# Rotated rows, stack parts and maximum rows through DRAM in few DMAs

**Profile.** How to read it: one execution, slowest core, us unless ns; L and a number is a source line. 1 busy time by engine, 2 the same in 40 slices (tenths; PEclk the granted TensorE clock), 3 DMA queues, 4 the chain that set the end, 5 groups by cost and what they waited for, 6 DMA issues and landing times.

```text
span 3489.7 us, 36743 instructions
## 1 busy us (share of the span) xinstructions
PE 3009.4 (86%) x12501; PEld 2316.8 (66%) x12501; DVE 1503.5 (43%) x2247; ACT 1245.3 (36%) x1767; POOL 880.0 (25%) x455
## 2 busy tenths in 40 slices
PE   7999999999999996677777767776777799999998
PEld 4788866888888874455555545554554588888887
DVE  4344444422222234656565555656556442222221
ACT  1233322333333322444444444444444322222221
POOL 0010100111111102444444444444445300000000
PEclk9999999999999998888888888888888899999999
DMA  4321223311111123333343434343333321110010
GB/s 173 115 78 39 78 88 103 94 43 48 35 36 44 36 86 109 91 89 106 84 114 83 114 83 114 83 115 83 110 88 89 112 82 39 39 35 30 28 36 27
DMA packets 279036, 268.70 MB, mean 77 GB/s; under 512 B 91920, under 2 KB 174072, under 8 KB 278920
## 3 DMA queue, kind: packets, MB, share of 16 engines
q1 hardware_dynamic: 278920, 267.27, 25.9%
HBM read 161.44 MB, written 38.34 MB: 57 GB/s over the span
## 4 chain that ended last, share of the span: by engine, by line
PE 54%; SPq 27%; issue 6%; DVE 5%; DMA 5%; ACT 2%; POOL 1%; ACTq 0%; DVEq 0%; POOLq 0%
PE psum L1215 17%; PE psum L1217 17%; PE psum L1216 17%; SPq L447 11%; SPq L522 8%; SPq L473 4%; DMA denominators<-denominator_rows 2%; PE psum L1238 2%; SPq L539 1%; DMA work<-inverse_rows 1%; DVE minus_max L925 1%; SPq L431 1%; POOL pe_operands L605 1%; SPq L478 1%; PE psum L1264 1%
## 5 line engine op out<-in xcount | busy, mean ns | idle before, releaser
L1215 PE MATMUL psum<-pe_operands 128*128 128x512 f32 x3200 | 1305.8, 408 | 325.9 <-DVE work L899 195.0
L1216 PE MATMUL psum<-pe_operands 128*128 128x512 f32 x3200 | 1281.3, 400 | 0.0
L1217 PE MATMUL psum<-pe_operands 128*128 128x512 f32 x3200 | 1280.6, 400 | 0.0
L1215 PEld LDWEIGHTS psum<-pe_operands 128*128 128x128 f32 x3200 | 622.2, 194 | 517.1 <-DVE work L899 216.9
L605 POOL TENSOR_TENSOR pe_operands<-work,pe_operands 128x1024 fp32r<-128x1024 f32 x256 | 633.2, 2478 | 677.3 <-ACT pe_operands L1151 676.9
L1217 PEld LDWEIGHTS psum<-pe_operands 128*128 128x128 f32 x3200 | 621.1, 194 | 136.0
L1216 PEld LDWEIGHTS psum<-pe_operands 128*128 128x128 f32 x3200 | 623.1, 195 | 126.0
L844 DVE TENSOR_TENSOR pe_operands<-work,pe_operands 128x512 fp32r<-128x512 f32 x256 | 187.8, 733 | 995.0 <-ACT pe_operands L1101 995.0
L1146 ACT ACTIVATE work<-psum 128x1024 f32<-128x1024 f32 x256 | 261.4, 1021 | 275.9 <-PE psum L1459 259.2
L925 DVE TENSOR_REDUCE minus_max<-psum 128x2 fp32r<-128x1024 f32 x256 | 312.4, 1220 | 102.3 <-PE psum L1446 100.6
L590 POOL TENSOR_TENSOR work<-work 128x512 f32<-128x512 f32 x96 | 127.7, 1352 | 698.6 <-DVE work L873 403.5
(11 more groups left out here) (100 smaller groups left out, 2046.2 us busy)
## 6 DMA issues: line engine op xcount, KB each, us to landing
pe_operands<-rotary_T SPq DMA_DIRECT2D x768, 64.0 KB, 2.0
pe_operands<-qk_weights_split SPq DMA_DIRECT2D x64, 512.0 KB, 3.9
work<-in_x SPq DMA_DIRECT2D x16, 1024.0 KB, 6.4
work<-x_after_a SPq DMA_DIRECT2D x16, 1024.0 KB, 7.0
weight_stage<-in_W SPq DMA_DIRECT2D x64, 256.0 KB, 3.0
work<-work SPq DMA_DIRECT2D x512, 32.0 KB, 1.9
work<-x_after_c SPq DMA_DIRECT2D x16, 1024.0 KB, 6.1
conditioning_weights<-in_Wc SPq DMA_DIRECT2D x6, 2048.0 KB, 11.5
```

What stands on the lines that cost most here:

```text
L1215: pe.matmul(out, xh, wh, start=start, stop=False)
L1216: pe.matmul(out, xh, wl, start=False, stop=False)
L1217: return pe.matmul(out, xl, wh, start=False, stop=stop)
```

**Old kernel.**

| | before |
|---|---|
| measured time, median of 3 | 3495.02 us |
| profiled execution: time, span | 3491.48 us, 3489.7 us |
| busy over the whole span | PE 86%, PEld 66%, DVE 43%, ACT 36%, POOL 25% |
| chain that ended last, by engine | PE 54%, SPq 27%, issue 6%, DVE 5%, DMA 5% |
| chain, SyncE's lines | L447 11%, L522 8%, L473 4%, L539 1%, L431 1%, L478 1% |
| PE clock, first 16 of 40 slices | 9 tenths or more of full speed |
| PE clock, next 16 slices (phase PC) | 8 tenths |
| PE clock, last 8 slices | 9 tenths or more |

**Reference program.**

```python
xn = layer_norm(x, norm1_g, norm1_b) * (1 + scale_msa[:, None, :]) + shift_msa[:, None, :]
q = (xn @ Wq).reshape(B, N, H, D).transpose(0, 2, 1, 3)      # B 8, N 512, H 16, D 32
k = (xn @ Wk).reshape(B, N, H, D).transpose(0, 2, 1, 3)
v = (xn @ Wv).reshape(B, N, H, D).transpose(0, 2, 1, 3)
q = q * cos + rotate_half(q) * sin      # rotate_half: cat(-x[..., 1::2], x[..., ::2])
k = k * cos + rotate_half(k) * sin
attn = softmax(jnp.einsum('bhnd,bhmd->bhnm', q, k) * D ** -0.5)
out = jnp.einsum('bhnm,bhmd->bhnd', attn, v).transpose(0, 2, 1, 3).reshape(B, N, C) @ Wo
x = x + gate_msa[:, None, :] * out
```

**Change tried.** Three kinds of copies within SBUF become a store to DRAM and a load from it, each in few DMAs. For rotated rows two stores and one load replace eight copies of 16 rows per unit. For the stacks one store per unit of both parts of four heads and three loads (one for each copy, four heads at once) replace 24 copies; the stack semaphores count groups, not pairs of heads, and PE waits once per four heads. For a maximum row one store of the transposed tile and one load replace four copies. A head's denominators go from the row of SLD straight to their place in DEN, 128 partitions of four, without the DRAM row between; the inverse rows are broadcast in one DMA and not four. The addition of the rotated rows and the two steps behind it on ACT and DVE come one half-head later.

```diff
 N_UNITS = len(UNIT_TURN)
+STACK_LOADS = [(0, 0, -8), (1, 0, -6), (0, 1, 0), (1, 1, 0), (0, 2, 8), (1, 2, 10), (0, 3, 16), (1, 3, 16)]
 FIRST_HALF, LAST_HALF = -15, NP + 11
...
         gates_d = nc.dram_tensor("gates", (4, B, D), F32, kind="Internal").ap()
-        den_rows, inv_rows = (nc.dram_tensor(x, (2, HG, S), F32, kind="Internal").ap() for x in ("denominator_rows", "inverse_rows"))
+        inv_rows = nc.dram_tensor("inverse_rows", (2, HG, S), F32, kind="Internal").ap()
+        rs_d = nc.dram_tensor("rotated_rows", (2, HG, 2, HD // 2, S), F32, kind="Internal").ap()
+        max_d = nc.dram_tensor("minus_max_rows", (2, P, 32), F32, kind="Internal").ap()
+        stack_d = nc.dram_tensor("stack_parts", (2, 2, HD, HG, 2, S), F32, kind="Internal").ap()
         wqk_d = nc.dram_tensor("qk_weights_split", (P, 2, 2 * KC, B, 64), F32, kind="Internal").ap()
...
-                def stack(w, pair):
-
-                    G, half = pair // 2, pair % 2
-                    slot, rows = 2 * (pair % 4), 64 * half
+                def store_parts(w, G):
+
                     sp.wait_ge(c_ql, 2 * G + w + 1)
-                    since(sp, c_st, 4 * pair - 12)
+                    since(sp, c_stk[w][G % 2], 48 * (G // 2))
+                    sp.dma_start(stack_d[w, G % 2].rearrange("i q a f -> q i (a f)"), NAT[:, 2 * w:2 * w + 2, :].bitcast(F32)).then_inc(c_nst[w], 16)
+
+                def load_stacks(w, G):
+
+                    sp.wait_ge(c_nst[w], 16 * (G + 1))
+                    since(sp, c_st, 8 * G - 8)
+                    base = 18944 + 4096 * (G % 2)
                     for copy in range(3):
                         part = (0, 0, 1)[copy] if w == 0 else (0, 1, 0)[copy]
-                        for x in range(2):
-                            dst = (QT, KT)[w][slot + x][HD * copy:HD * copy + HD]
-                            src = NAT[rows + HD * x:rows + HD * x + HD, 2 * w + part, :]
-                            sp.dma_start(dst.bitcast(F32), src.bitcast(F32)).then_inc(c_stk[w][pair % 4], 16)
+                        dst = R[HD * copy:HD * copy + HD, base:base + 4096].rearrange("i (q w f) -> i q w f", q=HG, w=2)[:, :, w]
+                        sp.dma_start(dst.bitcast(F32), stack_d[w, G % 2, :, :, part]).then_inc(c_stk[w][G % 2], 16)
...
                             sp.wait_ge(c_mt, E + 1)
-                            for s in range(TT):
-                                sp.dma_start(QT[E % 8][96:97, P * s:P * s + P].bitcast(F32), MT[E % 2][s::32]).then_inc(c_row[E % 2], 16)
+                            sp.dma_start(max_d[E % 2], MT[E % 2][:]).then_inc(c_mst, 16)
+                        unit = UNIT_START.get(at - 3)
+                        if unit and unit[0] in "qk":
+                            u = rotary(*unit)
+                            sp.wait_ge(c_rsst, 32 * (u + 1))
+                            since(sp, c_add, u)
+                            sp.dma_start(RP, rs_d[u % 2].rearrange("h o i f -> (h o i) f")).then_inc(c_perm, 16)
+                        for w, g, when in STACK_LOADS:
+                            m, k = (at - when) // HALVES, (at - when) % HALVES
+                            if k == 0 and 0 <= m < B:
+                                load_stacks(w, KC * m + g)
                         E = at // 2 - 2
...
                             G, q = E // HG, E % HG
+                            if q == 0:
+                                since(sp, c_deni, G - 1)
                             sp.wait_ge(c_ocp, E + 1)
-                            sp.dma_start(den_rows[G % 2, q:q + 1, :], SLD[2 * HD:2 * HD + 1, :]).then_inc(c_den[q], 16)
+                            sp.dma_start(DEN[:, G % 2, q], SLD[2 * HD:2 * HD + 1, :]).then_inc(c_den[q], 16)
                         E = at // 2 - 3
...
                             sp.dma_start(inv_rows[G % 2].rearrange("q (p i) -> p q i", i=S // P), DENI[:, G % 2]).then_inc(c_denst, 16)
-                        for w, half, when in ((0, 0, 6), (0, 1, 8), (1, 0, 8), (1, 1, 8)):
-                            if j == when and 0 <= n < B:
-                                stack(w, 2 * (KC * n + 2) + half)
-                        for w, half, when in ((0, 0, 12), (1, 0, 12), (0, 1, 16), (1, 1, 16)):
-                            if j == when and 0 <= n < B:
-                                stack(w, 2 * (KC * n + 3) + half)
-                        for w, half, when in ((0, 0, 22), (0, 1, 24), (1, 0, 24), (1, 1, 24)):
-                            if j == when and n + 1 < B:
-                                stack(w, 2 * KC * (n + 1) + half)
-                        if j == 28 and n + 1 < B:
-                            stack(0, 2 * (KC * (n + 1) + 1))
-                        if j == 30 and n + 1 < B:
-                            stack(1, 2 * (KC * (n + 1) + 1))
-                        if j == 0 and n < B:
-                            for w in range(2):
-                                stack(w, 2 * (KC * n + 1) + 1)
                         if j == 16 and 0 <= n < B - 1:
...
                         if at == NP - 14:
-                            for s_ in c_stk[0] + c_stk[1]:
-                                sp.wait_ge(s_, 96 * NH // 8)
+                            for s_ in c_nst:
+                                sp.wait_ge(s_, 16 * KC * B)
                         if at >= NP - 14 and at < NP - 6:
...
                     else:
+                        E = (at + 1) // 2
+                        if 0 <= E < NH:
+                            sp.wait_ge(c_mst, 16 * (E + 1))
+                            sp.dma_start(QT[E % 8][96:97, :].bitcast(F32), max_d[E % 2].rearrange("(b s) c -> s b c", b=4)[0:TT]).then_inc(c_row[E % 2], 16)
+                        unit = UNIT_START.get(at - 6)
+                        if unit and unit[0] in "qk":
+                            store_parts("qk".index(unit[0]), KC * unit[1] + unit[2])
                         unit = UNIT_START.get(at - 2)
...
                             sp.wait_ge(c_uev, units_done(*unit))
-                            since(sp, c_add, u)
-                            for h in range(HG):
-                                for o in range(2):
-                                    at_o = HD * h + HD // 2 * (1 - o)
-                                    sp.dma_start(RP[at_o:at_o + HD // 2], RS_C[HD * h + o:HD * h + HD:2]).then_inc(c_perm, 16)
+                            since(sp, c_perm, 16 * (u - 1))
+                            for o in range(2):
+                                sp.dma_start(rs_d[u % 2, :, 1 - o], RS_C[o::2]).then_inc(c_rsst, 16)
                             G = u // 2 + 1
...
                                 load_qk_weights(u % 2, G % KC)
-                        E = (at - 5) // 2
-                        if 0 <= E < NH and E % HG == HG - 1:
-                            G = E // HG
-                            for s_ in c_den:
-                                sp.wait_ge(s_, 16 * (G + 1))
-                            since(sp, c_deni, G - 1)
-                            sp.dma_start(DEN[:, G % 2], den_rows[G % 2].rearrange("q (p i) -> p q i", i=S // P)).then_inc(c_dencp, 16)
                         E = (at - 7) // 2
...
                             since(sp, c_on, G)
-                            for r_ in range(HG):
-                                sp.dma_start(RC[HD * r_:HD * r_ + HD], inv_rows[G % 2, r_].partition_broadcast(HD)).then_inc(c_rcld, 16)
+                            sp.dma_start(RC, inv_rows[G % 2].unsqueeze(1).broadcast_to([HG, HD, S])).then_inc(c_rcld, 16)
                         if 1 <= n < B:
...
                         dve.tensor_tensor(RT[u % 2], PS[:, 7, :], COS_T, ALU.mult).then_inc(c_cos, 1)
-                        since(dve, c_perm, 128 * u)
+                        since(dve, c_rsst, 32 * u)
                         dve.tensor_tensor(RS_C, PS[:, 7, :], SIN_T, ALU.mult).then_inc(c_uev, 1)
...
-                    dve.wait_ge(c_perm, 128 * (u + 1))
+                    dve.wait_ge(c_perm, 16 * (u + 1))
                     dve.wait_ge(c_cos, u + 1)
...
                     dve.wait_ge(c_max, 2 * E + 2)
-                    since(dve, c_row[E % 2], 64 * (E // 2))
+                    since(dve, c_mst, 16 * (E - 1))
                     dve.transpose(MT[E % 2][:], MN[E % 2][:].bitcast(F32)).then_inc(c_mt, 1)
...
-                    dve.wait_ge(c_dencp, 16 * (G + 1))
+                    for s_ in c_den:
+                        dve.wait_ge(s_, 16 * (G + 1))
                     since(dve, c_denst, 16 * (G - 1))
...
                 def normalise(G):
-                    dve.wait_ge(c_rcld, 64 * (G + 1))
+                    dve.wait_ge(c_rcld, 16 * (G + 1))
                     dve.wait_ge(c_oadd, HG * (G + 1))
...
                             max_row(E)
-                    unit = UNIT_START.get(at - 3)
+                    unit = UNIT_START.get(at - 4)
                     if unit and unit[0] in "qk":
                         add_rotated(rotary(*unit))
```

(23 more changed lines are left out.)

**After the run.** Run time went up by 6.0%.

The changed kernel takes 3704.47 us (median of 4 runs, 3697.59 to 3712.16) against 3494.03 us for the kernel before (median of 4): 1.0604 times as long (95% interval 1.0591 to 1.0617), 210 us slower. The profiled execution took 3712.16 us, its span is 3710.0 us.

A forecast was written before the change was run, and what follows sets the result against it. SyncE's DMA issuing was taken to bound the rotary attention stage, about 1,396 us; shrinking to 0.70 to 0.86 of that frees 195 to 415 us. Leaning low for added latency, it subtracted 270 us: 3225 us, range 3110 to 3340.

The forecast's parts named there:

- SyncE's issuing sets the time, and the change halves it: Rotary attention stage: about 280 DMAs per sequence become about 130, issuing 165 us against 77 us, of some 174 us.
- The added hops take 2 to 4 us each: Rotary attention stage: maximum rows, rotated rows and stack parts now make two hops, 2 to 4 us each, SyncE waiting.
- Nearly three half-heads cover the two hops of a maximum row: Rotary attention stage: from its scores to its use a maximum row has about 12 us, which covers two hops.
- the bracket of 195 to 415 us: Rotary attention stage shrinks to between 0.70 and 0.86 of 1,396 us, so 195 to 415 us go.
- the five sixths assumed: Rotary attention stage after the change: PE's matmuls fill five sixths of the time, against 72% at the present clock.
- the gain behind the issues: Rotary attention stage: the queue stops being the limit, the engines' own chain takes over, and 195 to 415 us go.
- all added latency: Rotary attention stage: two-hop transfers and SyncE's in-order waiting favour the smaller half of 195 to 415 us; 270 us subtracted.
- The way named for a slower end: Rotary attention stage: in-order waits for DRAM stores hold back maximum rows each half-head; 3% longer, about 3535 us; slower 0.06.

**Why the prediction was wrong.**

**The main cause.** The change gathered many copies into few transfers, and the largest of them, the store of the stack parts, was written with a size of four outermost. It moved its 512 KB in 8.9 us with 3.3 packets at once, as if on four of the 16 DMA engines. Later transfers landed late behind it, the 16 KB store of a maximum row after a median of 8.4 us (1.4 us at best), and SyncE and then PE waited for them. With only the layout of that store changed, partition outermost, it took 1.9 us at 11.2 packets at once, the row's store landed in 5.1 us, and the whole kernel took 3380.38 us: 324 us less than the changed kernel's 3704.47 us and 3.3% faster than before instead of 6.0% slower. Cutting the store into four at unchanged addresses gave 3403.09 us, so it was the form and not the place in DRAM.

**"SyncE's issuing sets the time, and the change halves it": right.** The program's DMA issues went from 2,482 to 1,266 (a unit's stack copies from 12 to 4; the 24 in the section on the change are those of a Q and a K unit together). SPq, SyncE's issuing, fell from 27% to 7% of the chain, and with the one store mended the kernel was faster than before by 116 us (3496.05 to 3380.38 us).

**"The added hops take 2 to 4 us each": the step that failed.** I read 3.9 us for 512 KB from a load of weights with 128 partitions outermost and put it on the new stores. The narrow form was in the diff and I did not look at the order of the dimensions. The stack store took 8.9 us; in 90 us of the changed kernel's chain, stored rotated rows and the broadcast of inverse rows, which have four outermost too, took 5 to 13 us each. The weights themselves slowed from 3.9 to 6.7 us, and not by the stack store: with it alone wide they took 6.5 us, and 4.0 us once the rotated rows, stored just ahead of them, and the inverse rows were wide as well.

**"Nearly three half-heads cover the two hops of a maximum row": wrong too, on its own account.** With the maximum rows alone through DRAM in the kernel before, the time rose by 105 us to 3600.78 us, at a store of 2.8 us; the second issue came one step later in SyncE's fixed order, behind up to 19 other issues, and PE's wait for the row went from 50 to 274 us. In the changed kernel, putting the row back to direct copies gave 203 us (3501.59 us); with the wide stack store 55 us (3380.38 to 3325.02 us). So some 148 of the 203 us are there only together with the narrow stack store. The other 55 us are not the hop alone: with the stack store wide the row's store still landed in 5.1 us, and in 3.4 us when the rotated rows' stores and the inverse rows' broadcast were wide too, so others still held it up.

**The sum.** I took 270 us off, for 3225 us between 3110 and 3340 (the bracket of 195 to 415 us alone would give 3080 to 3300). With the stack store wide and the maximum rows copied directly 171 us came (3495.84 to 3325.02 us). In 1700 to 2300 us PE was then busy 476 of 600 us, 79%, close to the five sixths assumed, at a clock of 0.89. The term that stays too large even so is the gain behind the issues. For all added latency I went down from the middle of the bracket, 305 us, by 35 us, and gave nothing for denominators and inverse rows; the landings of rotated rows, denominators and inverse rows were still 56% of the chain from 2000 to 2300 us in that kernel. Whether their form or their hops cost the remaining 100 us stays open: with the stack store, the rotated rows' stores and the inverse rows' broadcast all wide, at 480 more issues, the kernel took 3408.98 us. SyncE's waits for stored rotated rows went from 183 us (stack store alone wide) to 3 us there, but the issues of these stores became 21% of the chain. The changes to the denominators and the steps that come one half-head later were not undone by themselves.

**The way named for a slower end** (waits in order for stores through DRAM hold back the maximum rows) is what happened, but I gave it 6% and 3535 us, 170 us too little, because I priced it with a wide transfer, one with 128 partitions outermost.

**What to carry to other kernels.**

Before many DMAs are gathered into one, read the outermost dimension of both its sides: in this kernel four there undid the gain of 1,216 saved issues, and the same bytes with 128 outermost gave it back. Price a new transfer from one of the same form, not of the same size. And here a small transfer on the critical path paid for the large ones ahead of it in the queue (8.4 us for 16 KB, 1.4 us at best), and its second hop also for its place in the issuing engine's order.

**What was not expected of the hardware.**

One store can crawl with 3.3 packets at once, and hold up those behind it, while the average shows room: the DMA share in the stretches shown was 0.43 and 0.45 in the slowest kernel and 0.56 in the fastest. Such stores hold up the issuing engine too: the issue of a row's store took 4.6 us in the median, and up to 5.59 us, where a stack store and rotated rows' stores had been issued in the 9 us before it, and 0.33 us where neither had; with the stack store wide it took 0.59 us in that place. And at equal bytes four DMAs for one were faster (3403.09 against 3704.47 us), though each of the four costs an issue.
